# Masking 24 of the 80 exponentiated score tiles on GpSimd by an integer product, in a fused attention and expert kernel

## The chip, the cores and the metric

The kernel runs on one core of a Trainium2 chip. The metric is the time of one execution on the device in microseconds (us), the median over the runs. The engines are TensorE (PE in the profile, with its weight loads as PEld), VectorE (DVE), ScalarE (ACT), GpSimd (POOL) and the DMA issuer SyncE (SP).

## The reference

A cross-attention layer and a mixture of experts, in float32. `x` is 2 x 1024 tokens of width 256, the context has 154 rows for each batch, and there are 16 heads of width 16.

```python
q = (layernorm(x) @ Wq)                      # 16 heads of 16
attn = einsum('bhnd,bhmd->bhnm', q, k) * scale
attn = where(mask[:, None, :, :], neg, attn) # mask is (2, 1024, 154), one for all heads
attn = softmax1(attn)                        # softmax with one more zero logit
x = x + (einsum('bhnm,bhmd->bhnd', attn, v) @ Wproj + bproj)
x = x + moe(layernorm(x))                    # 8 experts, top 1, capacity 384, gelu
```

## The kernel before

**Tiling.** The 2048 tokens are cut into four chunks of 512 (two for each batch). The scores of a chunk are computed transposed, keys on the 128 partitions and 512 tokens along the free dimension. Each chunk has 20 score tiles of 128x512: two halves of the heads, and in each half ten units. Units 0 to 7 each hold one head against the first 128 keys; units 8 and 9 pack the 26 remaining keys of four heads each. `pt` is a ring of ten such tiles (`UN = 10`), so unit `u` of a half is written over unit `u` of the half before.

**One score tile.** `scores(c, i)` on PE first multiplies the transposed mask by an identity matrix into a PSUM bank (L1006), where the mask is 0 for a key that counts and -1e30 for one that doesn't, and then adds the keys times the queries (L1009; L1013 for the rest keys). The maximum of each head and token rides along as a further row of the queries. There are two PSUM banks for scores, so tile n waits for the exponential of tile n-2. `exponentials(c, i)` on ACT writes `pt` from the bank (L1385). `values(c, half, batch)` on PE multiplies `pt` by the values (L1030, L1033): batch 0 needs units 0 to 3, batch 1 units 4 to 7, batch 2 the rest.

**The maxima.** While chunk c has its scores, exponentials and values, chunk c+1 is scanned: 20 times PE computes a masked tile of untransposed scores (L969 and L970, L973 and L975) into one of two banks, and DVE takes its maxima (L1625, L1628). PE waits at scan n for the read of scan n-2. The last chunk has nothing to scan.

**The order.** Every engine works through the same list of steps in order. `schedule()` gives each step a slot; a chunk has 21 slots (`SLOTS`), one score tile to a slot for the first 20, and tables written out by hand (`SCANS_AT`, `VALUES_AT`, `DIVIDE_AT`, ...) place all others: scans, value batches, `divide` (DVE: transposes of the values' bank, L1648, reciprocal, product L1653, transpose back, L1660), `fold` (PE: output projection, L1107; DVE: sum and statistics), routing (`pick`, `place`, `slot`), and the preparation of chunks 2 and 3 (`stats`, `norm`, `turn`, `proj`, `mask`). Steps of one slot are sorted by a rank; scores come first.

**POOL in these chunks.** It makes small powers for the norms (L736, L786, L788), adds the projection's bias to `x` (L748, in `norm`), adds a bias to the router's side sums (L795), and in the step `spread` fills the values' and keys' buffers of the second batch (`fill_values`, `zero_keys`, `selectors`: L725, L726, L657, L658, L774, L777). In the same step DVE spreads the keys of the second batch over head blocks (L1615). After the attention comes a tail (the last fold, routing) and then the eight experts (L1241, L1259), where POOL subtracts weights (L846).

## Time and profile before

| | |
|---|---|
| median of 3 runs | 316.75 us (316.72 to 316.76) |
| the profiled execution | 316.55 us |
| its span, first to last instruction | 314.8 us |
| PE, DVE, ACT, POOL busy | 90%, 67%, 57%, 48% of the span |
| scores of chunks 0, 1, 2, 3 begin near | 38, 81, 115, 150 us |
| end of the last value batch | 174.3 us |
| experts' matmuls | 195.5 to 306 us |

The span is what the trace shows; the 1.75 us between it and the execution's own time lie outside the instructions. A matmul's recorded duration holds its wait in the pipeline, so what a matmul costs is read from the distance between the starts of matmuls that follow each other.

### The profile page before, as it was taken

The numbers are of one execution on the slowest core, as the hardware profiler recorded it, in microseconds if no ns is written. First come the engines' busy times: TensorE is split into PE (matmuls) and PEld (weight loads), VectorE is DVE, ScalarE is ACT, GpSimd is POOL, SyncE is SP. The second block draws the span as 40 slices with busy tenths as digits, with TensorE's granted clock in tenths as the row PEclk, the third lists the DMA queues.
The fourth block names the chain that finished last, engine by engine and source line by source line (L and its number), as shares of the span: only waits on it lengthen the run. The fifth ranks groups of instructions, "written<-read, shape, count | busy, mean of one in ns | idle before, by whom it ended". The sixth has DMA issues, their size and how long they took to land.

```text
span 314.8 us, 5552 instructions
## 1 busy us (share of the span) xinstructions
PE 281.8 (90%) x1846; PEld 198.4 (63%) x1846; DVE 210.4 (67%) x507; ACT 180.9 (57%) x336; POOL 151.4 (48%) x217
## 2 busy tenths in 40 slices
PE   1889799989999999999999912999999999999991
PEld 0636346454463536534443702999999999999991
DVE  2788185557897838877679762678674866373780
ACT  6443944745426634254836433589793979393970
POOL 6689994774014100000010047348989686838182
PEclk9999999999999999999999965799999999999999
DMA  7965179001380056000303666465566666630000
GB/s 244 267 154 128 24 166 300 4 2 46 80 186 0 1 172 168 0 3 17 123 2 134 234 174 213 101 237 176 178 191 222 193 213 162 221 93 19 25 23 13
DMA packets 31764, 38.63 MB, mean 123 GB/s; under 512 B 7107, under 2 KB 25047, under 8 KB 31729
## 3 DMA queue, kind: packets, MB, share of 16 engines
q1 hardware_dynamic: 29425, 33.05, 35.5%
q0 software_dynamic: 2304, 5.14, 5.7%
q8 instruction: 20, 0.33, 0.4%
q14 instruction: 15, 0.12, 0.1%
HBM read 24.93 MB, written 8.03 MB: 105 GB/s over the span
## 4 chain that ended last, share of the span: by engine, by line
PE 77%; DVE 8%; ACT 7%; DMA 3%; issue 2%; POOL 2%; POOLq 0%; ACTq 0%; DVEq 0%
PE bank L1241 15%; PE bank L1259 14%; PE bank L1006 6%; PE bank L1030 5%; PE bank L969 4%; PE bank L1009 4%; PE bank L970 4%; PE bank L1033 4%; PE bank L1107 4%; PE bank L903 3%; PE bank L1013 2%; PE bank L1220 2%; PE bank L893 2%; DMA xg<-rows,tok_load 1%; PE bank L975 1%
## 5 line engine op out<-in xcount | busy, mean ns | idle before, releaser
L1385 ACT ACTIVATE pt<-bank 128x512 f32<-128x512 f32 x80 | 46.5, 597 | 45.3 <-PE bank L1009 35.4
L1625 DVE TENSOR_REDUCE mx<-bank 128x4 f32<-128x512 f32 x64 | 41.8, 683 | 11.7 <-PE bank L970 11.2
L1532 ACT ACTIVATE h<-bank,b1T 128x256 f32<-128x256 f32 (+1 forms) x64 | 34.5, 539 | 23.2 <-PE bank L1241 21.5
L846 POOL TENSOR_TENSOR w_lo<-w_sb,w_hi 128x512 fp32r<-128x512 f32 x26 | 32.8, 1291 | 23.7 <-ACT w_hi L1539 23.7
L1259 PE MATMUL bank<-w_hi,h_hi 128*128 128x256 f32 x136 | 40.5, 298 | 0.2 <-DVE h_lo L1900 0.2
L1259 PE MATMUL bank<-w_hi,h_lo 128*128 128x256 f32 x136 | 38.3, 282 | 0.0
L1259 PE MATMUL bank<-w_lo,h_hi 128*128 128x256 f32 x136 | 38.3, 281 | 0.0
L786 POOL TENSOR_SCALAR var<-xr 128x1 f32<-128x1 f32 (+1 forms) x7 | 1.6, 226 | 73.6 <-DVE xr L1682 57.9
L1009 PE MATMUL bank<-qs,ks_main 128*128 128x512 f32 x64 | 36.2, 580 | 0.0
L970 PE MATMUL bank<-kd_hi,q_hi 128*128 128x512 f32 x64 | 35.0, 583 | 0.0
L1533 ACT ACTIVATE h_hi<-bank,b1T 128x256 fp32r<-128x256 f32 (+1 forms) x64 | 34.6, 540 | 0.0
L1900 DVE TENSOR_TENSOR h_lo<-h,h_hi 128x256 fp32r<-128x256 f32 (+1 forms) x64 | 29.3, 472 | 7.3 <-ACT h_hi L1533 6.4
L1006 PE MATMUL bank<-maskT,identb 128*128 128x512 bf16 x80 | 30.9, 386 | 1.5 <-ACT pt L1385 1.1
L853 POOL DMA_INDIRECT xg<-rows,tok_load x24 | 25.9, 1080 | 11.4 <-issue 7.0
L1241 PE MATMUL bank<-gT_hi,w_hi 128*128 128x256 f32 (+1 forms) x128 | 29.6, 314 | 0.8 <-ACT gT_hi L1505 0.8
L1241 PE MATMUL bank<-gT_lo,w_hi 128*128 128x256 f32 (+1 forms) x128 | 29.2, 310 | 0.0
L1241 PE MATMUL bank<-gT_hi,w_lo 128*128 128x256 f32 (+1 forms) x128 | 29.1, 309 | 0.0
L866 POOL DMA_INDIRECT out_dram<-xg,tok_store x24 | 25.2, 1051 | 7.6 <-issue 6.1
L969 PE MATMUL bank<-negm,identb 128*128 128x512 bf16 x64 | 24.9, 389 | 1.5 <-ACT q_hi L1331 1.0
L1259 PEld LDWEIGHTS bank<-w_hi,h_hi 128*128 128x128 f32 x136 | 25.9, 190 | 0.6 <-DVE h_lo L1900 0.6
L1259 PEld LDWEIGHTS bank<-w_lo,h_hi 128*128 128x128 f32 x136 | 25.7, 189 | 0.0
L1259 PEld LDWEIGHTS bank<-w_hi,h_lo 128*128 128x128 f32 x136 | 25.7, 189 | 0.0
(214 smaller groups left out, 620.3 us busy)
## 6 DMA issues: line engine op xcount, KB each, us to landing
w_sb<-in_L_ffn_w_dram SPq DMA_DIRECT2D x16, 1024.0 KB, 5.6
qs<-q_hi SPq DMA_DIRECT2D x32, 128.0 KB, 2.4
xr<-in_x_dram SPq DMA_DIRECT2D x4, 512.0 KB, 5.1
qs<-q_lo SPq DMA_DIRECT2D x16, 128.0 KB, 2.4
out_dram<-xr SPq DMA_DIRECT2D x4, 512.0 KB, 4.0
rows<-xr SPq DMA_DIRECT2D x3, 520.0 KB, 3.4
ks_main<-k_dram SPq DMA_DIRECT2D x12, 64.0 KB, 2.2
wkv_sb<-in_L_xattn_Wkv_dram SPq DMA_DIRECT2D x1, 512.0 KB, 5.1
```

The costliest lines, as they stand in the source:

```text
L846: p.tensor_tensor(w2_lo[e % 2][:, fs, :], w2_sb[e % 2][:, fs, :], w2_hi[e % 2][:, fs, :].bitcast(F32), ALU.subtract).then_inc(w2lo_made, 1)
L969: mm(ps[:, :], identb[:, :], m_, start=True, stop=False)
L970: ins = mm(ps[:, :], q_hi[c % 2][:, half, tok_], kd_hi[:, half, 4 * h4:4 * h4 + 4, 0:P], start=False, stop=True)
L1006: mm(ps[:, :], identb[:, :], maskT[c % 2][:, 0 if a is not None else 1, :], start=True, stop=False)
L1009: ins = mm(ps[:, :], ks_main[b][:, g, a, :], qs[c % 2][:, g, :], start=False, stop=True)
L1241: ins = mm(ps[:, 0:width], w_[s][:, k, chunk], g_[:, s, k, 0:width], start=(n == 0), stop=(n == 3 * KC - 1))
L1259: ins = mm(ps[:, 0:D], h_[:, f, tile_], w_[s][:, f, :], start=False, stop=(f == FC - 1 and n == 2))
L1385: a.activation(pt[:, n % UN, :], st_bank[n % 2][:, :], ACT.Exp, scale=SCALE).then_inc(exp_done, 1)
L1532: a.activation(h32[:, f % HB, 0:width], h_bank[f % 4][:, 0:width], ACT.Gelu, bias=b_)
L1533: a.activation(h_hi[:, f, 0:width], h_bank[f % 4][:, 0:width], ACT.Gelu, bias=b_).then_inc(h_made, 1)
L1625: v.tensor_reduce(mx[:, t, 4 * u:4 * u + 4], scan_bank(c, n)[:, :].rearrange("p (h m) -> p h m", h=4), AX_X, ALU.max).then_inc(scan_read, 1)
L1900: v.tensor_tensor(h_lo[:, f, 0:width], h32[:, f % HB, 0:width], h_hi[:, f, 0:width].bitcast(F32), ALU.subtract).then_inc(hlo_made, 1)
```

## The change

In chunks 1 and 2, for units 0, 1, 2, 4, 5 and 6 of both halves (`KEPT`, 12 tiles to a chunk, 24 in all), the mask's matmul is left out and the keys' matmul opens the bank. ACT takes the exponential of the unmasked score, and POOL then multiplies the tile's bits as 32-bit integers by 1 or 0, in place. The integers stand in `keepT`, which POOL makes once for each of the two chunks from the transposed mask. The value batches 0 and 1 of these chunks wait for POOL's product as well as for the exponential. The steps `fill_values`, `zero_keys` and `selectors` for the second batch leave the step `spread` for one of their own, `prepare`, five slots ahead of where `spread` now stands. Many slots in the tables change by one to ten; all sizes, all other instructions and their number stay.

```diff
-SCANS_AT = ([0, 0, 1, 1, 2, 2, 4, 4, 6, 6, 7, 8, 8, 10, 10, 13, 13, 15, 16, 17],
-            [0, 1, 3, 3, 4, 4, 5, 5, 6, 7, 7, 8, 9, 10, 12, 12, 15, 15, 16, 17],
-            [0, 0, 1, 2, 4, 4, 5, 5, 6, 6, 7, 8, 9, 10, 12, 13, 14, 15, 15, 16])
-VALUES_AT = ([4, 11, 11, 14, 18, 20], [7, 7, 10, 15, 20, 21], [5, 10, 10, 18, 20, 20], [8, 11, 11, 16, 20, 20])
-DIVIDE_AT = ([11, 14, 18], [11, 14, 15], [11, 19, 19], [12, 17, 21])
-LAST_DIVIDE_AT = ([20, 20, 22], [21, 21, 21], [21, 23, 25])
-FOLD_AT = ([24, 25, 26, 27], [24, 25, 27, 28], [25, 27, 30, 31])
+SCANS_AT = ([0, 0, 1, 1, 2, 2, 4, 4, 6, 6, 7, 8, 8, 9, 12, 13, 13, 15, 16, 17],
+            [1, 1, 3, 3, 4, 4, 5, 5, 6, 7, 7, 8, 9, 10, 12, 12, 13, 14, 16, 16],
+            [0, 0, 1, 2, 4, 4, 5, 5, 6, 6, 7, 8, 9, 10, 12, 13, 15, 15, 16, 16])
+VALUES_AT = ([4, 11, 11, 14, 19, 20], [7, 7, 10, 16, 20, 21], [4, 10, 10, 20, 20, 20], [7, 10, 11, 16, 23, 24])
+DIVIDE_AT = ([13, 13, 17], [11, 18, 19], [11, 21, 22], [11, 17, 21])
+LAST_DIVIDE_AT = ([21, 21, 23], [21, 21, 21], [23, 23, 24])
+FOLD_AT = ([24, 25, 26, 27], [24, 25, 26, 27], [26, 26, 29, 32])
...
-ROUTE_AT = (32, 30, 33)      KEYS_AT = 17   SPREAD_AT = 19   NORM_AT = (9, 9)    TURN_AT = (11, 13)  PROJ_AT = (19, 19)
+ROUTE_AT = (31, 29, 35)      KEYS_AT = 18   SPREAD_AT = 20   NORM_AT = (9, 10)   TURN_AT = (12, 11)  PROJ_AT = (13, 19)
-MAX_AT = (18, 19, 18)   PLACE_AT = (61, 70, 80)   SLOT_AT = (72, 75, 93)   FUSE_AT = 5
+MAX_AT = (18, 17, 18)   PLACE_AT = (61, 67, 80)   SLOT_AT = (75, 89, 91)   FUSE_AT = 10
-HIGH1_AT = (4, 4, 6, 6)   LOW1_AT = (7, 9, 15, 16)    ADD_AT = 23   SIDE_TURN_AT = (6, 15, 22)
+HIGH1_AT = (3, 4, 1, 6)   LOW1_AT = (10, 10, 24, 20)  ADD_AT = 25   SIDE_TURN_AT = (6, 16, 22)
+KEPT = ((), (0, 1, 2, 4, 5, 6, 10, 11, 12, 14, 15, 16), (0, 1, 2, 4, 5, 6, 10, 11, 12, 14, 15, 16), ())
+PREPARE_AT = 15
...
+            def keep(c):
+                pool.wait_ge(small_act, act_count(("maskT", c)))
+                if kept_count(2 * UN * c):
+                    pool.wait_ge(kept_made, kept_count(2 * UN * c))
+                p.tensor_scalar(keepT[:, :], maskT[c % 2][:, 0, :], 0.0, None, ALU.is_equal).then_inc(keep_made, 1)
+            def kept(c, i):
+                n = 2 * UN * c + i
+                if i == KEPT[c][0]:
+                    keep(c)
+                pool.wait_ge(keep_made, keep_count(c + 1))
+                pool.wait_ge(exp_done, n + 1)
+                p.tensor_tensor(pt[:, n % UN, :].bitcast(I32), pt[:, n % UN, :].bitcast(I32), keepT[:, :], ALU.mult).then_inc(kept_made, 1)
...
-                mm(ps[:, :], identb[:, :], maskT[c % 2][:, 0 if a is not None else 1, :], start=True, stop=False)
+                if i not in KEPT[c]:
+                    mm(ps[:, :], identb[:, :], maskT[c % 2][:, 0 if a is not None else 1, :], start=True, stop=False)
...
-                    ins = mm(ps[:, :], ks_main[b][:, g, a, :], qs[c % 2][:, g, :], start=False, stop=True)
+                    ins = mm(ps[:, :], ks_main[b][:, g, a, :], qs[c % 2][:, g, :], start=(i in KEPT[c]), stop=True)
...
+                if batch < 2 and KEPT[c]:
+                    pe.wait_ge(kept_made, kept_count(UN * hf + (4, 8)[batch]))
```

## Rows read from the trace of the kernel before

**Rows 1.** The page: busy time of the engines, and the busy tenths of 40 slices.
```profile
PE 281.8 (90%) x1846; PEld 198.4 (63%) x1846; DVE 210.4 (67%) x507; ACT 180.9 (57%) x336; POOL 151.4 (48%) x217
...
PE   1889799989999999999999912999999999999991
...
POOL 6689994774014100000010047348989686838182
```

**Rows 2.** The page: the chain that ended last, shares by engine.
```profile
PE 77%; DVE 8%; ACT 7%; DMA 3%; issue 2%; POOL 2%; POOLq 0%; ACTq 0%; DVEq 0%
```

**Rows 3.** Busy time in stretches: chunk 0, 1, 2, 3, and tail.
```profile
core 0: us, PE busy (x) PEld busy (x) DVE busy (x) ACT busy (x) POOL busy (x), PEclk, DMA share, GB/s
39.00:81.00 42.00, 40.54 (x254) 20.86 (x254) 27.46 (x48) 21.19 (x46) 25.43 (x58) 1.00 0.36 101
81.00:115.30 34.30, 34.07 (x172) 16.78 (x170) 26.45 (x67) 17.32 (x34) 5.29 (x8) 1.00 0.30 73
115.30:150.10 34.80, 34.55 (x220) 16.60 (x218) 27.51 (x70) 14.42 (x27) 1.51 (x3) 1.00 0.27 71
150.10:174.30 24.20, 23.00 (x153) 10.37 (x151) 18.42 (x61) 14.12 (x28) 1.27 (x2) 1.00 0.22 77
174.30:195.50 21.20, 8.57 (x66) 6.78 (x63) 12.06 (x56) 8.59 (x17) 8.88 (x14) 0.72 0.70 224
```

**Rows 4.** PE in order of time: scans and masked scores that follow each other.
```profile
107.24 0.39 PE L969 MATMUL bank<-negm,identb 128*128 128x512 bf16 x1
107.28 0.58 PE L970 MATMUL bank<-kd_hi,q_hi 128*128 128x512 f32 x1
107.71 0.39 PE L1006 MATMUL bank<-maskT,identb 128*128 128x512 bf16 x1
107.75 0.58 PE L1009 MATMUL bank<-qs,ks_main 128*128 128x512 f32 x1
108.17 0.39 PE L973 MATMUL bank<-negm,identb 128*128 128x512 bf16 x1
```

**Rows 5.** Busy time in shorter stretches inside chunks 1 and 2.
```profile
81.00:96.30 15.30, 15.18 (x75) 8.18 (x73) 14.61 (x40) 5.20 (x10) 1.28 (x2) 1.00 0.56 127
96.30:115.30 19.00, 18.89 (x98) 8.60 (x97) 11.84 (x28) 12.12 (x25) 4.01 (x6) 1.00 0.09 29
118.50:127.80 9.30, 9.30 (x66) 5.27 (x63) 8.81 (x20) 4.12 (x7) 0.25 (x1) 1.00 0.55 128
137.90:145.90 8.00, 8.00 (x43) 3.74 (x43) 7.23 (x13) 4.67 (x8) 0.00 (x0) 1.00 0.00 0
```

**Rows 6.** DVE in order of time: the last two steps of a `divide`.
```profile
144.35 0.69 DVE L1653 TENSOR_TENSOR attt<-ot,rz 128x512 f32<-128x512 f32 x1
145.13 0.71 DVE L1660 STREAM_TRANSPOSE att<-attt 128x512 f32<-128x512 f32 x1
```

**Rows 7.** Lines of POOL alone: durations ns min/median/max, first and last start us, forms.
```profile
L846 POOL TENSOR_TENSOR w_lo<-w_sb,w_hi x26: 1272/1290/1335, 208.8 to 299.9; 128x512 fp32r<-128x512 f32 x26
...
L716 POOL TENSOR_SCALAR negm<-mask_sb x4: 1488/1493/1532, 12.0 to 60.0; 128x512 bf16<-128x512 uint8 x4
...
L736 POOL TENSOR_TENSOR rstd<-var,neghalf x4: 1006/1047/1924, 6.6 to 96.4; 128x4 f32<-128x4 f32 x4
...
L738 POOL TENSOR_TENSOR std<-var,rstd x4: 198/204/838, 7.8 to 97.5; 128x4 f32<-128x4 f32 x4
```

**Rows 8.** ACT and POOL in order of time near the middle of chunk 1.
```profile
100.50 1.88 ACT L1385 ACTIVATE pt<-bank 128x512 f32<-128x512 f32 x3
...
100.67 2.80 POOL L748 TENSOR_TENSOR xr<-xr,bp_sb 128x256 f32<-128x256 f32 x4 [2.95 <-ACT xn L1339]
```

**Rows 9.** DVE and POOL in order of time where their operations overlap.
```profile
13.18 1.49 DVE L1615 TENSOR_TENSOR kd_hi<-k_hi,headsel 128x1280 fp32r<-128x1280 f32 x1
...
70.74 5.00 DVE L1615 TENSOR_TENSOR kd_hi<-k_hi,headsel 128x1280 fp32r<-128x1280 f32 x2
...
77.08 0.69 DVE L1592 TENSOR_TENSOR q_lo<-bank,q_hi 128x512 fp32r<-128x512 f32 x1 [1.34 <-PE bank L903]
...
32.73 0.61 POOL L777 CAST ks_rest<-pairsel 32x512 fp32r<-32x512 f32 x1
...
70.64 1.93 POOL L774 CAST ks_main<-pairsel 32x2048 fp32r<-32x2048 f32 x1
72.64 1.76 POOL L777 CAST ks_rest<-pairsel 32x512 fp32r<-32x512 f32 x1
```

**Rows 10.** Granted clock at the tail's end and the experts' start.
```profile
188.00:196.00 8.00, 1.56 (x6) 1.19 (x7) 1.40 (x4) 2.51 (x2) 6.24 (x6) 0.50 0.71 222
196.00:207.00 11.00, 11.00 (x75) 10.74 (x74) 8.12 (x20) 6.46 (x18) 3.06 (x4) 0.79 0.52 151
```

More of the change, by code:

```diff
@@ L112, in schedule @@
             at(SPREAD_AT, 10, "spread", 1, 0)
+            at(PREPARE_AT, 24, "prepare", 1, 0)
             at(TURN_W_AT[0], 17, "turn_w", 0, 0)
@@ L405, in build @@
         over = sa("over", [P, TT])
+        keepT = sa("keepT", [P, CH], I32)
         b2_left = ot[0:B2R, 0, 0:D]
@@ L457, in build @@
         mask_main_made = sem("mask_main_made")
+        keep_made, kept_made = sem("keep_made"), sem("kept_made")
         xn_dve, var_made, rstd1_made, aggr_made = sem("xn_dve"), sem("var_made"), sem("rstd1_made"), sem("aggr_made")
@@ L471, in unit_of, with kept_count, keep_count @@
             return (u // 4, u % 4) if u < 8 else (None, u - 8)
+        def kept_count(n):
+            return sum(2 * UN * c + i < n for c in range(NCH) for i in KEPT[c])
+        def keep_count(c):
+            return sum(bool(KEPT[i]) for i in range(c))
         def pv_batch_of(u):
@@ L804, in run @@
                         std_x1(c, i)
-                    if step == "spread":
+                    if step == "prepare":
                         fill_values(1)
```

60 lines of the change are left out of this document (34 added, 26 removed).

## The prediction

> **What bounds the kernel now.** I read the page first: PE is busy 90% of the span, and the only slices where it isn't nearly full are the start, the tail between attention and experts, and the end [rows 1]. POOL is nearly idle in exactly the slices of chunks 1 and 2. The chain that ended last lies on PE for 77% [rows 2]. A busy PE is not a PE at its peak, so I then took the stretches of the four chunks [rows 3]: in chunks 1 and 2 PE shows 34.07 of 34.30 us and 34.55 of 34.80 us busy, and DVE 26.45 and 27.51 us, that is 77% and 79%. POOL has 5.29 and 1.51 us. Last I looked at PE in order of time, to see whether the matmuls come at the engine's own pace or wait. Two pairs (a mask and a product each) start at 107.24 and 107.71 and the next at 108.17 [rows 4]: 0.93 us for four matmuls of 512 columns, 0.232 us each, without a hole. Chunks 1 and 2 are bound by PE. What the reader should also see is how near DVE is in some stretches: 14.61 of 15.30 us from 81.0 to 96.3, 8.81 of 9.30 us from 118.5 to 127.8, 7.23 of 8.00 us from 137.9 to 145.9, but only 11.84 of 19.00 us from 96.3 to 115.3 [rows 5]. Scans alternate between two banks, so PE can run only two scans ahead of DVE.
>
> **What is removed.** 24 mask matmuls of 512 columns. The recorded duration of 0.39 us holds the pipeline; the distance of starts gives 0.232 us [rows 4]. 24 x 0.232 = 5.6 us of PE in two stretches that PE bounds. Their weight loads overlap with matmuls and cost nothing. That is the most this part can give.
>
> **What of it arrives.** Where DVE is nearly full too, PE can gain only DVE's idle time. Before, the six removed tiles of chunk 1's first half fall into 81.0 to 96.3: 1.4 us of PE against 15.30 - 14.61 = 0.7 us of idle DVE; 0.7 arrives. Chunk 1's second half has 7 us of idle DVE: all of 1.4 arrives. Tile 0 of chunk 2 (near 115.0): 0.2. The five others of its first half fall into 118.5 to 127.8: 1.2 us against 0.5; 0.5 arrives. Its second half falls into 137.9 to 145.9: 1.4 us against 0.8 [rows 5]. But there the new tables move the product and the transposing back of `divide` from slots 19, 19 to 21, 22, out of the stretch, 0.69 + 0.71 = 1.4 us of DVE [rows 6], so I let all of 1.4 arrive. Sum: 0.7 + 1.4 + 0.2 + 0.5 + 1.4 = 4.2 us. The bounds are 3.6 us (nothing moved) and 5.6 us (the new slots take DVE's work out of every full stretch; chunks 1 and 2 have 15.1 us of idle DVE in sum [rows 3]).
>
> **What is added on POOL.** 24 products of 128x512 with two inputs in SBUF. No integer product of POOL is in the trace. The nearest row in shape is the subtraction L846, 1.29 us for 128x512 [rows 7]. That the operation matters on POOL is seen in two rows of one shape, 128x4: a power takes 1.05 us and a product 0.20 us [rows 7]. So I take 1.3 us, with 1.27 us as the lower end and a few times that as an upper end that I can't exclude. `keepT` twice, by the one-input L716: 1.49 us [rows 7]. Chunk 1: 12 x 1.3 + 1.5 + 5.3 = 22.4 us of POOL in a stretch of about 32; chunk 2: 15.6 + 1.5 + 1.5 = 18.6. POOL has room. As to delays: a tile's value batch comes well behind it. In the first half of chunk 1 a slot takes about 1.7 us (34.3 / 21 = 1.6 on the average), longer than a product of 1.3, so POOL keeps pace, and batches 0 and 1 both stand in slot 7, after tile 7. The tightest place is chunk 1, slots 10 to 16: POOL's order has tile 10, then `norm` for chunk 3 with 2.80 us of bias sums that wait for ACT [rows 8], then tiles 11 and 12, and batch 0 of the second half stands in slot 16. In the old time tile 10's exponential ends near 101.1 us [rows 8]; 1.3 us for its product, 2.8 us for the sums, 2.6 us for the two products give 107.8, against 107.7 for the end of slot 16's scan [rows 4], and three of the removed matmuls (0.7 us) lie between. So at most 0.8 us of wait, taken as 0.2. Behind this wait on PE stand all its later scans and scores, and DVE and ACT wait for those. The upper bound of the unknown price comes with the rivals.
>
> **What POOL does to DVE.** Here the trace shows something that speaks against the change. DVE's L1615 has two SBUF inputs. One took 1.49 us at 13.18, when POOL's overlapping work read little; the two at 70.74 took 5.00 us together, while POOL copied `pairsel` in two CASTs, and the second of these took 1.76 us where it had taken 0.61 us at 32.73 [rows 9]. Arithmetic: 5.00 - 2 x 1.49 = 2.0 us lost on DVE, 1.15 us lost on POOL; the operations stood behind each other. In chunks 1 and 2 DVE has about 20 operations with two SBUF inputs (products of `divide`, maxima, `pick`, `place`), and POOL will be reading SBUF 34 us of some 65. A meeting costs DVE half of 1.3 us on the average: 20 x 0.5 x 0.65 = 6.5 us on DVE at most, of which most falls where DVE has idle time, and the new tables keep the large product out of the slots 10 to 16 with POOL's bursts (slots 18 and 21). I charge the end with 0.3 us of chunk 1 (its `pick` in slots 10 to 12) and 0.2 us elsewhere.
>
> The Trainium skill, "SBUF — State Buffer", section "Who interferes with whom", says that a VectorE instruction with two SBUF inputs and a GpSimd one that reads SBUF exclude each other for the whole instruction, and that one with at most one SBUF input is not touched. The rows at 70.74 agree with it. By it the scans' reductions and the transposes, which read PSUM or one input, keep their pace.
>
> **What is moved.** `prepare` leaves DVE's `spread`, so the 2.0 us above come back on DVE before chunk 1. They are worth nothing at the end: DVE idles 1.34 us right behind, at 77.08, waiting for PE's projection [rows 9]. Without this cover they would be worth at most 2.0 us. The two CASTs now stand by slot 15, with POOL having nothing to hide. The other slots move work within chunks 0 and 3 whose PE is busy 40.54 of 42.00 and 23.00 of 24.20 us [rows 3]; what waits they mend or make I can't read from the old trace, and take as 0, between -1 and +2 us. Nothing is changed in the tail and in the experts; all of it, its loads too, starts from the last value batch and shifts.
>
> **The clock.** PE's granted clock is at half, 1.2 GHz, from the tail on, after PE has been idle, and full again a few microseconds after the experts' matmuls begin: 0.50 until 196.0, 0.79 in the 11 us after [rows 10], so 2 x 0.21 x 11 = 4.6 us more at half. An earlier start can meet its rise sooner or later; the whole stretch costs 4.6 / 2 = 2.3 us at most, and DVE's subtractions bound part of it. I take 0, and +-1 for the range. In chunks 1 and 2 PE stays over 90% busy, so I expect full clock.
>
> **Sum.** 4.2 - 0.2 - 0.5 = 3.5 us, and I round up to 4.0, because the slots were all placed for the lighter PE and part of the 1.4 us that I let go to DVE can come back. 316.55 - 4.0 = 312.55 us for the profiled execution, which stood 0.2 us under the median of its runs; so 312.7 us.
>
> **The rivals.**
> *DVE becomes the bound.* For it: the three full stretches, and the blocking by POOL at 70.74. If only the lower bound of 3.6 arrives and blocking takes 1 to 3 us of it, the gain is 0.6 to 2.6: 314.1 to 316.1. Against: 15.1 us of idle DVE. The rule of exclusion named above is the mechanism of this rival; by it alone, with all 6.5 us of meetings on DVE inside full stretches, it would go on to no gain. Chance 0.22 (of it 0.03 within 0.2% of before).
> *The integer product is slow, and POOL is the bound* (the one that ends slower). Place: chunks 1 and 2. POOL's sum is 24t + 3.0 + 6.8 against 69.1 us of stretch: slower than before from t = 2.5 us. At t = 3 us: 81.8 - 69.1 = 12.7 us more, 329. For it: the power's row, 5 times the product's. Against: a product of 4 columns is as short as any. Chance 0.13.
> *The slots give more.* Full 5.6 us, and waits of chunks 0 and 3 mended for 0.5 to 3: 308.3 to 310.7. For it: chunk 3 has 1.2 us and chunk 0 1.5 us of open PE idle, plus small holes. Chance 0.12.
> *The change does its part but nothing comes of it*, because waits for `kept_made` replace the matmuls, 5 us in sum: 316.75. Each value batch (8 of them) would have to wait 0.6 us; the slots leave more. Chance 0.04.
> *Forecast*, 311 to 314: chance 0.49.
>
> **Numbers.** Two runs of this kernel differ by under 0.02%; what a measurement can tell from no change is taken as 0.2%, 0.6 us. Faster: 0.49 + 0.12 + 0.19 = 0.80. Same: 0.03 + 0.04 = 0.07. Slower: 0.13. The range that leaves out the slow product (0.13) and the far end of the better slots (0.05) is 309.8 to 316.3; the forecast's own is 311.0 to 314.0.
>
> **What would show it.** L1006 counts 56 instead of 80. Chunks 1 and 2 together (69.1 us before) take about 65; chunks 0 and 3 as before within 1. POOL's new line has 24 operations at about 1.3 us; its two of `keepT` about 1.5. Waits of L1030's weight loads for POOL stay under 1 us in sum. L1615 goes back to 1.49 us. L1653 or the small operations of `pick` show single longer durations, up to 1.3 us more. DVE's share in chunks 1 and 2 rises above 80%. The prediction is wrong if the product takes over 2 us, if DVE is full with PE idle for more than 3 us in these chunks, or if chunk 0 or 3 change by more than 1.5 us.

## The result and the profile after

The changed kernel takes 318.15 us (median of 20 runs, 317.23 to 320.68) against 316.94 us of the kernel before, measured beside it (20 runs, 316.52 to 318.56). The ratio is 1.0034, with a 95% interval from 1.002 to 1.0048: slower by 1.2 us, where the prediction had it faster by 4. The profiled execution took 318.45 us; its span is 315.5 us.

The page of the changed kernel, to be laid beside [rows 1] and [rows 2] (busy time of the engines, the slices of PE and POOL, the chain that ended last by engine):

```profile
PE 279.0 (88%) x1809; PEld 197.6 (63%) x1822; DVE 212.2 (67%) x507; ACT 180.3 (57%) x336; POOL 183.5 (58%) x243
...
PE   1889799998997999999999713999999999999991
...
POOL 6689993792564935454010237157988786838262
...
q8 instruction: 19, 0.31, 0.4%
...
PE 70%; DVE 13%; ACT 7%; issue 4%; DMA 3%; POOL 2%; POOLq 0%; DVEq 0%; ACTq 0%
```

POOL has 32 us more, PE about 3 less. In the chain, PE's share falls from 77% to 70%, DVE's rises from 8% to 13%, and "issue", time in which an engine waits for nothing that the profile shows, from 2% to 4%. DVE and issue are where to look.

The stretches that answer to [rows 3], cut where the changed kernel's chunks begin:

```profile
core 0: us, PE busy (x) PEld busy (x) DVE busy (x) ACT busy (x) POOL busy (x), PEclk, DMA share, GB/s
39.00:81.00 42.00, 40.38 (x251) 20.92 (x254) 25.82 (x48) 21.07 (x46) 25.18 (x59) 1.00 0.34 97
81.00:116.00 35.00, 32.56 (x157) 16.19 (x160) 28.47 (x67) 17.36 (x34) 22.20 (x21) 1.00 0.36 90
116.00:149.50 33.50, 33.20 (x205) 16.01 (x207) 29.55 (x70) 14.06 (x27) 16.64 (x15) 1.00 0.27 67
149.50:172.95 23.45, 22.73 (x142) 10.04 (x143) 18.35 (x61) 13.89 (x28) 1.26 (x2) 1.00 0.20 68
172.95:195.30 22.35, 8.77 (x72) 7.01 (x72) 12.40 (x57) 8.59 (x17) 9.56 (x15) 0.75 0.72 218
```

DVE's busy time in chunks 1 and 2 rises from 26.45 and 27.51 to 28.47 and 29.55 us, though DVE has nothing new to do. In chunk 1 PE was open for 0.23 us and is now open for 2.44. The trace lacks the records of 13 mask matmuls (PE counts 1809 where PE's weight loads count 1822), so counts of L1040 are read from its loads; pad48 below, the same instructions with no record missing, is open for 2.43 us in chunk 1.

The new work on POOL (group of the line; busy, mean ns, idle before) is what the prediction said it would be, 24 products of 1.285 us:

```profile
L826 POOL TENSOR_TENSOR pt<-pt,keepT 128x512 int32<-128x512 int32 x24 | 30.4, 1285 | 25.6 <-ACT pt L1423 25.6
```

Where the time went, from the starts and ends of single instructions in both traces (us from the start of the span):

| point | before | after | difference |
|---|---|---|---|
| first exponential of chunk 0 | 39.41 | 39.45 | 0.04 |
| first exponential of chunk 1 | 81.44 | 81.25 | -0.19 |
| first exponential of chunk 3 | 150.51 | 149.77 | -0.74 |
| end of the last value batch | 174.32 | 172.92 | -1.40 |
| experts' first matmul | 195.55 | 195.26 | -0.29 |
| last expert but one, first matmul | 289.89 | 289.60 | -0.29 |
| last expert, first matmul | 299.21 | 300.11 | +0.90 |
| end of the span | 314.8 | 315.5 | +0.7 |
| the execution's own time | 316.55 | 318.45 | +1.9 |

So there are three losses behind an attention that ends only 1.4 us earlier: 1.1 us ahead of the experts, 1.2 us between the last two experts, and 1.2 us outside the span. Most of the first is not put down to the change: it is the gather of the first expert's rows, 5.42 us in this trace against 4.54 before, and a further execution of the same instructions (pad48 below) has nearly the old wait for it (4.9 us on DVE, 4.8 in the trace of before, where this one has 5.7). The other 0.2 us come with the new slots: from the last value batch to the issue of that gather it is 14.14 to 14.18 us in all eleven traces with the new tables, and 13.92 to 13.94 us in all five with the old. The second is in every profile of a kernel with this length of code on PE (after, pad48, norm_back, kept_only: 10.5 to 10.7 us from the last expert but one to the last, where it was 9.3), the third in all 20 runs of the changed kernel.

PE in order of time at the start of the last expert, of the changed kernel and then of the kernel before (L1295 is before's L1259, L1277 its L1241):

```profile
298.81 0.28 PE L1295 MATMUL bank<-w_hi,h_lo 128*128 128x256 f32 x1
300.11 0.48 PE L1277 MATMUL bank<-gT_hi,w_hi 128*128 128x256 f32 x2 [1.03 <-issue]
```

```profile
299.10 0.28 PE L1259 MATMUL bank<-w_hi,h_lo 128*128 128x256 f32 x1
299.21 0.44 PE L1241 MATMUL bank<-gT_hi,w_hi 128*128 128x256 f32 x2
```

The chain that ended last names it too: one of its pieces is

```profile
299.09 1.03 issue
```

PE waits for no semaphore there. What differs are the transfers of PE's own program. The trace has one of 16 KB for about every 10 us of experts: before at 283.4, 293.9, 299.4 and 304.9 us, after at 286.1, 297.5 and 301.2 us and then one at 317.4, behind the span. The page counts 19 of them inside, and 20 before. PE's compiled code is 3,008 bytes shorter, the length of 47 of its instructions (64 bytes each), so everything behind chunk 2 stands at another place within those 16 KB. These lengths are those of the compiled programs: pad47, block44 and slots_only below have the length of before again, and pad48, norm_back and kept_only have that of the changed kernel. The changed kernel's time outside the span is 2.4 to 3.0 us (median 2.66) in its runs; before it was 1.7 to 1.9 in all.

The second sight is DVE's. DVE, POOL and ACT of the changed kernel in order of time, at four places:

```profile
97.88 1.28 POOL L826 TENSOR_TENSOR pt<-pt,keepT 128x512 int32<-128x512 int32 x1 [0.41 <-ACT pt L1423]
98.21 0.18 DVE L1737 TENSOR_REDUCE lmax<-lg 128x4 f32<-128x32 f32 x1
98.42 0.78 DVE L1739 TENSOR_TENSOR below<-lg,lmax 128x32 f32<-128x32 f32 x1
99.13 0.15 DVE L1615 SCALAR_TENSOR_TENSOR nbias<-mv,rstd 128x4 f32<-128x4 f32 x1
99.31 1.58 ACT L1375 ACTIVATE xn<-xr,nbias,rstd 128x256 f32<-128x256 f32 x3 [1.58 <-DVE nbias L1615]
...
107.93 2.50 POOL L826 TENSOR_TENSOR pt<-pt,keepT 128x512 int32<-128x512 int32 x2
108.31 0.97 DVE L1673 TENSOR_TENSOR mxx<-mx,mxr 128x64 f32<-128x64 f32 x1
109.20 1.77 DVE L1691 TENSOR_TENSOR attt<-ot,rz 128x512 f32<-128x512 f32 x1
...
135.71 1.28 POOL L826 TENSOR_TENSOR pt<-pt,keepT 128x512 int32<-128x512 int32 x1 [1.83 <-ACT pt L1423]
135.75 1.26 DVE L1757 CAST before<-count 128x8 bf16<-128x8 f32 x1
...
142.77 2.53 POOL L826 TENSOR_TENSOR pt<-pt,keepT 128x512 int32<-128x512 int32 x2
143.71 0.43 DVE L1673 TENSOR_TENSOR mxx<-mx,mxr 128x64 f32<-128x64 f32 x1
144.07 1.27 DVE L1800 TENSOR_TENSOR lims<-onehot,limit 128x32 f32<-128x32 bf16 x1
```

`mxx` took 0.22 us before and takes 0.97, `below` 0.19 and takes 0.78, `attt` 0.69 [rows 6] and takes 1.77, the cast `before` 0.17 and takes 1.26, `lims` 0.15 and takes 1.27. Each meets one of POOL's products. `below` ends at 99.20 where the product ends at 99.16, `lims` at 145.34 where it ends at 145.30, `mxx` at 109.28 between the first and the second of two products (the pair ends at 110.43), and `attt`, which begins under the second, ends 0.54 us after it. The reduction L1737 at 98.21, with one input, is as fast as ever under the same product, and so are all reductions and transposes that meet one. But `before` is a cast with one input, and it too lasts until the product ends (136.99 and 137.01 us). With the second `mxx`, at 143.71, the excess over the usual times is 4.8 us in six meetings. The operation at 98.42 has a consequence on PE:

```profile
97.49 1.92 PE L1069 MATMUL bank<-pt,v_rest 128*32 128x512 f32 x16
99.35 0.49 PE L1043 MATMUL bank<-qs,ks_main 128*128 128x512 f32 x1
101.44 0.77 PE L926 MATMUL bank<-ident,xn 128*128 128x128 f32 x5 [1.60 <-ACT xn L1375]
```

PE turns the normed tokens of chunk 3 only after ACT has written `xn`, ACT waits for DVE's `nbias`, and `nbias` stands behind the blocked `below`.

### The profile page after: what moved, and what is told of

The parts are those of the page before. It is cut to its first block, busy times and chain, and to the rows that moved or that the text cites. A ratio compares the mean times of both kernels' runs of the same rounds, so it can differ in the third digit from the quotient of the medians.

```text
span 315.5 us, 5541 instructions
## 1 busy us (share of the span) xinstructions
PE 279.0 (88%) x1809; PEld 197.6 (63%) x1822; DVE 212.2 (67%) x507; ACT 180.3 (57%) x336; POOL 183.5 (58%) x243
## 4 chain that ended last, share of the span: by engine, by line
PE 70%; DVE 13%; ACT 7%; issue 4%; DMA 3%; POOL 2%; POOLq 0%; DVEq 0%; ACTq 0%
PE bank L1277 15%; PE bank L1295 14%; PE bank L1043 4%; PE bank L1066 4%; PE bank L1002 4%; PE bank L1003 4%; PE bank L1143 4%; PE bank L1069 3%; PE bank L936 3%; PE bank L1040 3%; PE bank L1047 2%; DVE mx L1663 2%; PE bank L1256 2%; DMA xg<-rows,tok_load 2%; PE bank L926 2%
## 5 line engine op out<-in xcount | busy, mean ns | idle before, releaser
L826 POOL TENSOR_TENSOR pt<-pt,keepT 128x512 int32<-128x512 int32 x24 | 30.4, 1285 | 25.6 <-ACT pt L1423 25.6
L1295 PE MATMUL bank<-w_hi,h_hi 128*128 128x256 f32 x136 | 40.4, 297 | 0.1
L1295 PE MATMUL bank<-w_hi,h_lo 128*128 128x256 f32 x136 | 38.3, 282 | 0.0
L1295 PE MATMUL bank<-w_lo,h_hi 128*128 128x256 f32 x136 | 38.3, 281 | 0.0
L1043 PE MATMUL bank<-qs,ks_main 128*128 128x512 f32 x64 | 33.8, 543 | 0.1
L1277 PE MATMUL bank<-gT_hi,w_hi 128*128 128x256 f32 (+1 forms) x128 | 29.7, 315 | 1.8 <-issue 1.0
L1277 PE MATMUL bank<-gT_lo,w_hi 128*128 128x256 f32 (+1 forms) x128 | 29.3, 311 | 0.0
L1277 PE MATMUL bank<-gT_hi,w_lo 128*128 128x256 f32 (+1 forms) x128 | 29.2, 311 | 0.0
L1295 PEld LDWEIGHTS bank<-w_hi,h_hi 128*128 128x128 f32 x136 | 25.9, 190 | 0.3 <-DVE h_lo L1938 0.3
L1295 PEld LDWEIGHTS bank<-w_lo,h_hi 128*128 128x128 f32 x136 | 25.7, 189 | 0.0
L1295 PEld LDWEIGHTS bank<-w_hi,h_lo 128*128 128x128 f32 x136 | 25.7, 189 | 0.0
L1277 PEld LDWEIGHTS bank<-gT_hi,w_hi 128*128 128x128 f32 x128 | 22.0, 199 | 2.4 <-issue 2.4
```

Source lines behind the costliest of these rows:

```text
L826: p.tensor_tensor(pt[:, n % UN, :].bitcast(I32), pt[:, n % UN, :].bitcast(I32), keepT[:, :], ALU.mult).then_inc(kept_made, 1)
L1043: ins = mm(ps[:, :], ks_main[b][:, g, a, :], qs[c % 2][:, g, :], start=(i in KEPT[c]), stop=True)
L1277: ins = mm(ps[:, 0:width], w_[s][:, k, chunk], g_[:, s, k, 0:width], start=(n == 0), stop=(n == 3 * KC - 1))
L1295: ins = mm(ps[:, 0:D], h_[:, f, tile_], w_[s][:, f, :], start=False, stop=(f == FC - 1 and n == 2))
```

## The experiments

The first four take the change apart; the others follow what they left open. Ratios are to the kernel before, measured beside each run. The attention is compared by the distance from chunk 1's first exponential to the end of the last value batch, called stretch A: 92.88 us before, 91.67 after. It repeats well: the three traces with the work of before have 92.87 to 92.91 us, the four of the changed kernel and its copies with other code lengths (after, pad48, pad47, block44) 91.67 to 91.69. A hole on PE is told below, where the text and not a line gives it, as the distance between the starts of two matmuls less the usual distance; the idle time in the lines, which starts from a modelled end, is 0.15 to 0.3 us less.

**1. The new slots without the products (slots_only).**

```diff
 KEPT = ((),
-        (0, 1, 2, 4, 5, 6, 10, 11, 12, 14, 15, 16),
-        (0, 1, 2, 4, 5, 6, 10, 11, 12, 14, 15, 16),
+        (),
+        (),
         ())
```

> The changed kernel with no tile kept for GpSimd: all 80 score tiles get the mask matmul, all slots as changed. Theory 1 (the new slots cost, the product gains): slower than the changed kernel by 1 to 4 us, that is 319 to 322 against 317 of before, and the hole of 1.8 us ahead of the turning of x in chunk 1 stays. Theory 2 (GpSimd's products block VectorE, the slots are good): within 1 us of before or faster, near 316, because no product blocks VectorE; the hole at the turning shrinks by the 0.6 us that one blocked operation of pick cost.

Measured: 317.08 us, ratio 1.001 (1.0002 to 1.0019). Stretch A is 93.18 us, no DVE operation is lengthened, PE's code has the length of before, the last expert starts 9.32 us after the one before it, and 1.7 to 1.8 us lie outside the span. The slots alone cost 0.2 to 0.3 us. They aren't neutral inside: chunks 1 and 2 lose 0.97 us, chunk 0 gains 0.25 and chunk 3 gains 0.66. A hole of 1.1 us ahead of the turn L926 is already there, so the blocked `below` only widens it.

**2. The products in the old slots (kept_only).**

```diff
-NORM_AT = (9, 10)    TURN_AT = (12, 11)    PREPARE_AT = 15
+NORM_AT = (9, 9)     TURN_AT = (11, 13)    PREPARE_AT = 19
... (and SCANS_AT, VALUES_AT, DIVIDE_AT, FOLD_AT and the rest as before)
```

> The kernel before with its own slots, and the 24 products on GpSimd instead of the 24 mask matmuls. Theory 1: 3 to 4 us under before, near 313.5, since the slots of before have no hole ahead of the turning. Theory 2: 0 to 2 us under before, with single VectorE operations of two inputs up to 1.3 us longer and about 4 us more of TensorE idle in chunks 1 and 2 than before.

Measured: 321.4 us (318.38 to 324.27), ratio 1.0129 (1.0092 to 1.0166), of six executions. Their times lie far apart: the three with the longest spans (319.2, 319.9 and 321.8 us) show a mean granted clock of 0.957 to 0.960, the other three (315.9, 317.0 and 318.7 us) 0.969 to 0.973. The profiled one took 318.84 us and is of the second kind. The wait that the prediction looked for at the tightest place is here and has its full size, because the value batch stands in slot 15 (PE and then POOL in order of time):

```profile
105.30 0.58 PE L1003 MATMUL bank<-kd_hi,q_hi 128*128 128x512 f32 x1
107.87 1.06 PE L1066 MATMUL bank<-pt,v_main 128*32 128x512 f32 x8 [1.99 <-issue]
...
103.32 0.73 POOL L763 TENSOR_TENSOR xr<-xr,bp_sb 128x256 f32<-128x256 f32 x1
104.01 6.68 POOL L826 TENSOR_TENSOR pt<-pt,keepT 128x512 int32<-128x512 int32 x5
```

The five products run without a pause from the end of the norm's bias sums at 104.0. The batch needs the first three; 104.01 + 3 x 1.285 = 107.87, the time at which it starts. The profile puts the wait to "issue", but it ends with the third product. The last expert is late here as well (10.5 us), and 1.8 to 3.0 us lie outside the span.

**3. Norm and turn of chunk 3's tokens in their old slots (norm_back).**

```diff
-NORM_AT = (9, 10)
-TURN_AT = (12, 11)
+NORM_AT = (9, 9)
+TURN_AT = (12, 13)
```

> The changed kernel with two slots put back as they were: norm for chunk 3 in slot 9 instead of 10, its turning in slot 13 instead of 11. Theory 1: the hole of 1.8 us ahead of the turning closes and the kernel is 1.3 to 1.8 us faster than the changed one. Theory 2: the hole only moves, since the blocked operations stand elsewhere too: under 0.7 us faster.

Measured: 317.82 us, ratio 1.0039 (1.0021 to 1.0058). The hole ahead of L926 is gone, and three smaller ones (0.47, 0.38 and 0.69 us of idle in the profile, where the first had 1.60) stand elsewhere; the span is 314.8 us. The last expert comes 10.7 us after the one before it, and 1.9 to 2.9 us lie outside the span. Stretch A is 91.29 us, 0.4 us less than in the changed kernel. So the 1.8 us hole was not what made the kernel slow.

**4. 48 empty instructions at the head of PE's program (pad48).**

```diff
+            for _n in range(48):
+                pe.nop()
```

> The changed kernel with 48 empty instructions at the head of TensorE's program, as many as the 24 removed matmuls with their weight loads, where TensorE waits for the first loads anyway. Theory 3 (the wait of 1.03 us ahead of the last expert, put down to no releaser, is fetching of instructions, and depends on where the code stands): the wait goes, 1 us faster than the changed kernel. Rival: it is bound to the branch or to a load, and stays at 1.0 us; the time stays too.

Measured: 317.94 us, ratio 1.0057 (1.0031 to 1.0082). It says nothing on the position: the compiler left the empty instructions out, and this is the changed kernel once more. It is of use as a second trace of it: 10.56 us to the last expert, 1.9 to 2.8 us outside the span, but the gather ahead of the experts at its normal 4.9 us.

**5. 47 semaphore increments at the same place (pad47).** They are instructions that stay, 64 bytes each, on a semaphore that nobody waits for. They take 0.15 us each and end at 8.0 us; PE's first matmul comes at 8.2 us instead of 5.9, and the first exponential of chunk 0 at 40.62 instead of 39.45. (The 4,000 bytes in the expectation are a miscount; the compiled code is 3,008 bytes shorter, and the 47 increments make it as long as before.)

```diff
+            for _n in range(47):
+                pe.sem_inc(padding, 1)
```

> The changed kernel with 47 semaphore increments of a semaphore that nobody reads at the head of TensorE's program, about as many instructions as TensorE lost by the change (4,000 bytes less code). The empty instructions of pad48 left TensorE's number of instructions in the trace as it was, so pad48 was the changed kernel again. Theory 3 (fetching of instructions): the 16 KB instruction transfers return to the places of before, the wait of 1.0 us ahead of the last expert goes, no transfer comes behind the span, and the time is 1 to 2.2 us under the changed kernel, near 316. Rival: wait and time stay.

Measured: 316.42 us, ratio 0.9977 (0.9967 to 0.9987). With more instructions and the same work the changed kernel is 1.7 us faster. The last expert starts 9.32 us after the one before it, 1.7 to 1.9 us lie outside the span, the transfers of code stand at 293.8, 299.6 and 305.4 us again, and the page counts 20:

```profile
q8 instruction: 20, 0.33, 0.4%
```

DVE's lengthened operations are all still there (4.8 us). So two causes are apart: what POOL does to DVE, and where the code lies. The following runs keep the code in place.

**6 and 7. POOL writes without reading (write_only_pad), and POOL does nothing (free_pad).** Both leave the mask of the 24 tiles out of the computation. Tokens then go to other experts, whose part of the time is not comparable (320.73 and 320.68 us in all); only stretch A is read.

```diff
-                p.tensor_tensor(pt[:, n % UN, :].bitcast(I32), pt[:, n % UN, :].bitcast(I32), keepT[:, :], ALU.mult).then_inc(kept_made, 1)
+                steps.up(p.memset(keepT[:, :], 0))
+                steps.settle()
+                steps.up(p.memset(keepT[:, :], 0))
+                steps.settle()
+                p.memset(keepT[:, 0:160], 0).then_inc(kept_made, 1)
... (free_pad instead:)
+                pool.engine_nop().then_inc(kept_made, 1)
```

> As pad47, but each of the 24 products is replaced by three fills of keepT, which write SBUF and read none, of nearly the product's length; the mask of the 24 tiles is left out. Theory 2 (a GpSimd operation that reads SBUF and a VectorE operation with two SBUF inputs exclude each other): the single long operations of VectorE (up to 1.1 us over their usual time, 3.7 us in sum) are gone, and the last value batch ends 1 to 3 us sooner than in pad47. Rival (waits for the products on the path of the values): VectorE's times are normal but the last value batch ends where it does in pad47.

> As pad47, but GpSimd does nothing in place of the 24 products than to raise the semaphore; the mask of the 24 tiles is left out. It shows the most that removing the 24 matmuls can give with these slots. Theory 2: as write_only_pad within 0.5 us. Rival (waits for the products): clearly sooner than write_only_pad. Theory 4 (VectorE and the order bound the chunks, and the matmuls' 5.6 us never arrive): the last value batch ends under 3 us sooner than in the kernel before.

Measured: stretch A is 91.69 us with the products (pad47), 90.52 with three fills in each product's place (0.53, 0.52 and 0.23 us, 1.28 in sum) that only write, 90.33 with nothing on POOL, and 93.18 with the mask matmuls (slots_only). Without work on POOL no DVE operation is lengthened. With the fills one is, the cast `before`, which lasts until the fill that it meets has ended (135.41 and 135.44 us); all with two inputs in SBUF are as short as ever:

```profile
134.89 0.52 POOL L829 MEMSET keepT<- 128x512 int32 x1 [1.80 <-issue]
134.98 0.46 DVE L1766 CAST before<-count 128x8 bf16<-128x8 f32 x1
```

Therefore: leaving 24 matmuls out is worth 93.18 - 90.33 = 2.85 us, waiting for POOL costs 90.52 - 90.33 = 0.19 us, and what the products do beyond such fills, the reading of SBUF, costs 91.69 - 90.52 = 1.17 us. The smallest of the three, 0.19, is still clear of the 0.04 us by which stretch A differs between traces of the same work.

Why 2.85 and not 5.6 shows in PE's cadence without the masks, here of free_pad (L1046 is the keys' matmul; compare its neighbours with [rows 4]):

```profile
104.61 0.40 PE L1046 MATMUL bank<-qs,ks_main 128*128 128x512 f32 x1
104.84 0.39 PE L1005 MATMUL bank<-negm,identb 128*128 128x512 bf16 x1
104.88 0.58 PE L1006 MATMUL bank<-kd_hi,q_hi 128*128 128x512 f32 x1
105.31 0.89 PE L1046 MATMUL bank<-qs,ks_main 128*128 128x512 f32 x2
106.03 0.39 PE L1005 MATMUL bank<-negm,identb 128*128 128x512 bf16 x1
```

Two keys' matmuls now follow each other from 105.31 to 106.03, 0.72 us for two, where 2 x 0.232 would be 0.46. The weight load of the second says why:

```profile
105.69 0.19 PEld L1046 LDWEIGHTS bank<-qs,ks_main 128*128 128x128 f32 x1 [0.42 <-ACT pt L1426]
```

It waits for the exponential of two tiles before to leave the bank, to which PE comes sooner without the mask, and the load, of 0.19 us, stands behind that wait. With a mask ahead, the load that waits is the identity's, 0.10 us, and the keys' load lies beside the mask's matmul. That the longer load makes the difference is argued from these rows, not shown by a run. In slots_only the same two tiles, with masks, take 0.93 us (106.00 to 106.93), so here two removed matmuls are worth 0.21 us instead of 0.46. Tile by tile, each with the distances of starts to its two neighbours, chunks 1 and 2 of free_pad and slots_only differ by about 3.5 us over the 24 tiles: 0.21 to 0.24 us where the tile stands between scans, 0.12 to 0.13 where it follows a value batch or where its neighbour has no mask either, and nothing for tiles such as the one at 99.65. These sums are estimates from the two traces. The remaining 0.7 us down to 2.85 appear in other matmuls and are not placed.

**8. Old norm and turn with the code in place (norm_back_pad).** The edits of 3 and 5 together.

> norm_back (norm for chunk 3 in slot 9, its turning in slot 13) with the 47 increments of pad47. Theory 1 and 3 together: 0.3 to 0.8 us faster than pad47, faster than before by 0.3 to 0.5%. Rival: as pad47, the hole at the turning only moved, as the trace of norm_back has it in three smaller holes.

Measured: 315.85 us, ratio 0.9963 (0.9948 to 0.9978), stretch A 91.31 us, 0.38 us less than pad47.

**9. The kernel before with 209 increments behind a branch (before_jump209).** The condition of the branch could be seen to be false when the kernel was compiled, and the block was dropped.

```diff
+            with pe.If((tiles_code & 3) > JT):
+                for _n in range(209):
+                    pe.sem_inc(padding, 1)
```

> The kernel before, its work untouched, with a block of 209 instructions in TensorE's program that is jumped over, put in the wait between tail and experts (TensorE idles there for over 5 us). 209 = 256 - 47: behind the block, the code stands to the 16 KB transfers (256 instructions of 64 bytes, an estimate from the transfer size) as in the changed kernel. Theory 3: the last expert starts 10.5 us after the one before it instead of 9.3, and the execution's time exceeds the span by more than 2.3 us instead of 1.8: 1 to 2.2 us slower than before, 318 to 319. Rival (those 2 us come from something else that the change does): as before, within 0.3 us.

Measured: 317.17 us, ratio 0.9997 (0.9985 to 1.001). It is the kernel before against itself but for one instruction, and it decides nothing; 12 makes the trial properly.

**10. The products in the old slots with the code in place (kept_only_pad).** The edits of 2 and 5 together.

> kept_only (all slots of before, 24 products on GpSimd) with the 47 increments. Theory 3: 1.2 to 2.2 us under kept_only, which was 321.4. Theory 1b (in the slots of before a value batch in slot 15 of chunk 1 waits for the products that stand behind the bias sums): the hole of 2.15 us ahead of the values stays, and the kernel is 0.5 to 2.5 us slower than pad47, 317 to 319. Rival: as fast as pad47, 316.4, the new slots did nothing.

Measured: 317.56 us, ratio 1.0017 (0.9997 to 1.0037), where the same work stood at 1.0129 without the increments: 3.6 us by the ratios. The position of the code can't be charged with all of it. The hole ahead of the value batch stays (2.16 us), and in this trace the granted clock falls behind it to half, from 108.3 to 111.7 us, after a stretch in which PE was busy for 1.41 of 3.40 us (kept_only_pad):

```profile
core 0: us, PE busy (x) PEld busy (x) DVE busy (x) ACT busy (x) POOL busy (x), PEclk, DMA share, GB/s
105.00:108.40 3.40, 1.41 (x10) 0.37 (x10) 3.33 (x6) 0.40 (x1) 3.40 (x3) 0.99 0.00 0
108.40:112.00 3.60, 3.60 (x11) 2.09 (x10) 2.41 (x4) 1.20 (x2) 3.44 (x4) 0.54 0.00 0
```

Stretch A is 94.08 us here and 92.53 in the trace of kept_only, which has the same hole and keeps its clock; all of the 1.55 us arise between 108 and 113 us. No other trace of this study has such a fall inside the attention. The low mean clock of three executions of kept_only, and of one of twelve here (0.959, span 318.6 us), speaks for more of them in executions that were not traced. So a long wait on PE has a second price in some executions, and the comparison of kept_only with kept_only_pad is not a clean measure of either. Against pad47, whose only difference are the slots, the new slots are worth 1.1 us with the products, part of it this clock, and cost 0.2 to 0.3 without them.

**11. The bias sums of chunk 3 moved to chunk 3 (late_sums).** To norm_back_pad, POOL's 2.8 us of sums leave chunk 1, the tightest place for the products.

```diff
+SUMS_AT = 2
+            at(t0 + SUMS_AT, 25, "sums", 3, 0)
```

> norm_back_pad with GpSimd's four bias sums for chunk 3 (2.8 us) taken out of norm and put into slot 2 of chunk 3, where it is idle. Theory 2: the products of tiles 11 to 16 of chunk 1 end 2.8 us sooner, and neither the maxima's sum nor the product of divide meets them: VectorE's 1.1 + 1.1 us of excess go, the hole of 0.9 us ahead of the maxima's turning closes, and the kernel is 0.4 to 1.2 us faster than norm_back_pad (315.85), near 315.2. Rival: the meetings only move to other operations; within 0.3 us of norm_back_pad.

Measured: 316.13 us, ratio 0.9961 (0.9946 to 0.9975), as norm_back_pad. Chunk 1 ends 0.87 us earlier, and chunk 2 gives it back, where PE is held up because `mxx` now falls under two products (DVE, POOL and PE in order of time):

```profile
141.56 2.52 POOL L832 TENSOR_TENSOR pt<-pt,keepT 128x512 int32<-128x512 int32 x2
142.81 1.35 DVE L1683 TENSOR_TENSOR mxx<-mx,mxr 128x64 f32<-128x64 f32 x1
144.22 0.60 PE L1026 MATMUL bank<-ident,mxx 128*16 128x128 f32 x4 [1.03 <-DVE mxx L1683]
```

0.22 us of work take 1.35, and PE waits for it. Chunk 3, which now has the sums, is 0.27 us longer besides. The meetings move with any shift of one engine's work against the other's.

**12. The kernel before, nothing but its experts' code moved (before_block206).** All work and all slots are those of before. The branch is never taken, but its condition hangs on a value that is loaded at run time.

```diff
             tiles_code = pe.value_load(more[0:1, 0:1], min_val=0, max_val=4 ** E - 1)
+            with pe.If(tiles_code > 4 ** E - 2):
+                for _n in range(206):
+                    pe.sem_inc(padding, 1)
```

> The kernel before, with all its work and all its slots, and a block of 206 semaphore increments behind a branch in TensorE's program, ahead of the experts, that is never taken at run time. The block lengthens TensorE's code by 13,376 bytes (206 increments and the branch), so that the experts' code stands where the changed kernel has it, one instruction transfer of 16,384 bytes later. The position theory (what the changed kernel loses behind the attention comes from where TensorE's code lies against the 16 KB instruction transfers): the attention as before, the last expert starts 10.5 us after the one before it instead of 9.3, the time outside the span is 2.4 us or more instead of 1.75, and the median is 318 to 319 us, ratio 1.004 to 1.007. The rival (the loss comes from something else in the changed kernel, such as the earlier start of the tail, and the 47 increments healed it by chance): 9.3 us, 1.75 us, ratio within 0.2% of one.

Measured: 320.4 us, ratio 1.0125 (1.0096 to 1.0153). The attention ends as before (174.08). The last expert starts 10.68 us after the one before it, and 2.4 to 2.6 us lie outside the span (median 2.50):

```profile
300.44 0.28 PE L1260 MATMUL bank<-w_hi,h_lo 128*128 128x256 f32 x1
301.92 0.48 PE L1242 MATMUL bank<-gT_hi,w_hi 128*128 128x256 f32 x2 [1.20 <-issue]
```

It is slower than was expected by some 1.5 us. In the trace they lie in the gather ahead of the experts: DVE waits 6.3 us for it instead of 4.8. An instruction transfer of 16 KB stands in that stretch (184 to 196 us, at 191.8), where the traces of before, after, pad47 and block44 have none. That it is the block's own, and that it lengthens the gather, is argued from this one trace, and a rival stands open: the trace of the changed kernel has a long gather too (5.7 us) without such a transfer. As in the changed kernel, one transfer comes behind the span, at 319.2 us; the page counts 20 inside, because this program is longer by nearly one. From the query of 184 to 196 us:

```profile
q8 instruction: 1, 0.02, 0.5%
```

**13. The changed kernel with the experts' code moved back (block44).** As 12, with `range(44)`, in the changed kernel.

> The changed kernel with a block of 44 semaphore increments behind a branch that is never taken, placed in TensorE's program ahead of the experts. With the branch it is 3,008 bytes, the length of the 47 instructions that the change removes, so the experts' code stands where the kernel before has it, and nothing is done at run time but the branch. The position theory: as with the 47 increments at the head, 316.4 us, ratio 0.997 to 0.999, 9.3 us from the last expert but one to the last, 1.8 us outside the span. The rival (the increments at the head helped in another way, by what they do at run time or by shifting the attention's code as well): 317.5 to 318.5 us, ratio 1.002 to 1.005, and 10.5 us.

Measured: 315.62 us, ratio 0.9952 (0.9939 to 0.9965); 9.32 us to the last expert, 1.7 us outside the span. The hole is gone (PE in order of time, at the last expert):

```profile
298.21 0.28 PE L1296 MATMUL bank<-w_hi,h_lo 128*128 128x256 f32 x1
298.32 0.45 PE L1278 MATMUL bank<-gT_hi,w_hi 128*128 128x256 f32 x2
```

The lengthened operations of DVE are unchanged (4.8 us), and so is stretch A (91.68 us). It is faster than pad47 by 0.8 us, which therefore lie outside stretch A; whether the increments at the head cost them by running, or by moving the code, was not tried.

**14. Both mended (norm_back_block44).** The edits of 3 and 13 together.

> The changed kernel with two edits that the runs point to: the norm and the turn of chunk 3's tokens in chunk 1's old slots (9 and 13 instead of 10 and 11), and the untaken block of 3,008 bytes ahead of the experts in place of increments that run. With the increments at the head this order stood at 0.9963 of the kernel before. If the block does all that the increments did and the increments themselves cost something at the start: 0.993 to 0.996, 315 to 315.6 us. If the two edits don't add up: as the block alone, 0.995 to 0.997. In both, 9.3 us from the last expert but one to the last and 1.8 us outside the span.

Measured: 315.54 us, ratio 0.9945 (0.9925 to 0.9965). It can't be told from block44: the 0.37 us by which stretch A is shorter (91.31 against 91.68) are too little for the whole time. These two are the fastest kernels of the study, 1.4 and 1.5 us faster than before.

## Why the prediction was wrong

The prediction said 312.7 us, a change of -4.0. The measurement says +1.2. The step that gave it the wrong sign is the sentence at the end of **What is moved**: "Nothing is changed in the tail and in the experts; all of it, its loads too, starts from the last value batch and shifts." It is wrong twice. PE's code in the experts stood elsewhere, which is the large part; and the new tables do change the tail, whose routing steps have other slots (one of them moves by 14, not by ten at most), for 0.2 us.

**The code's position, taken as 0, is worth +2.6 us.** No work in the experts was changed, but 47 instructions were taken out ahead of them. block44, with the length put back by a block that never runs, stands at 0.9952 where the changed kernel stands at 1.0034: 0.0082 x 317 = 2.6 us, and by the two intervals between 1.7 and 3.5. 1.2 us of it are the hole ahead of the last expert and 0.9 us the median time outside the span (2.66 against 1.75); the rest isn't placed. That the position alone does it, whatever the change, is shown by before_block206, which makes the same hole and the same long time outside the span with the work of before; slots_only has the changed slots and before's length of code, and has neither. The time outside the span doesn't hang on the length alone: with the changed length it was as short as before in 6 of 28 executions (1.84 to 1.89 us, in pad48, norm_back and kept_only), and in none of the changed kernel's 20. How the late transfer stalls PE at that very expert, and what the time outside the span consists of, isn't shown.

**What arrives of the removed matmuls: 4.2 us predicted, 2.85 measured** (slots_only against free_pad). This is the term of the prediction's sum that was mis-sized most. The prediction's "Their weight loads overlap with matmuls and cost nothing" was true of the masks' own loads and overlooked what the masks covered, as the trace of free_pad shows for some of the tiles: the keys' weight load and part of the wait for the bank. Its lower bound of 3.6 us allowed only for a full DVE and was no lower bound.

**POOL blocking DVE: 0.5 us predicted, 1.17 measured** (pad47 against write_only_pad). The mechanism was the right one and the size half. The rule quoted in the prediction from the Trainium skill, "SBUF — State Buffer", section "Who interferes with whom", agrees with the runs for operations with two SBUF inputs: they last until POOL's product ends, reductions with one input don't lengthen, and under a POOL that only writes the operations with two inputs don't lengthen either. But the prediction left out a condition of the section, which frees operations with one input only "outside the 2-port perf modes" and says that a copy, a cast or a `tensor_scalar` can enter these and then block as a whole. The cast `before` agrees with that: 1.26 us instead of 0.17 under a product, and 0.46 under a fill that only writes. So does the `tensor_scalar` `low` in late_sums, 0.75 instead of 0.17 us under one of POOL's bias sums. Six meetings make 4.8 us of excess, of which 1.17 reach the end. The prediction looked for them at `attt` and `pick`; `before` is of `pick`, `lims` is not, and the dearest per microsecond of work was `mxx`, 0.22 us of DVE for which PE stands and waits, as late_sums shows.

**Waits for the products: 0.2 us predicted, 0.19 measured.** The tightest place was named rightly. The size is luck in part: it was taken as a quarter of a bound of 0.8 us without a reason. In the old slots it costs 2.16 us (kept_only_pad).

**The slots of chunks 0 and 3, taken as 0:** they gain 0.25 and 0.66 us; chunks 1 and 2, in which the prediction credited the new slots with making room, lose 0.97 (slots_only).

**Smaller steps.** The masks' weight loads count 56, as predicted. Chunks 1 and 2 together take 68.5 us instead of 65, and DVE's share in them is 85%, above 80% as predicted. DVE's key product (L1653, L1615 before) is back at its undisturbed time:

```profile
L1653 DVE TENSOR_TENSOR kd_hi<-k_hi,headsel 128x1280 fp32r<-128x1280 f32 x4 | 5.9, 1484 | 0.1
```

The clock in chunks 1 to 3 is full, as before, and plays no part in the changed kernel. At the start of the experts it costs nothing either: from the experts' first matmul to that of the last expert but one it is 94.3 us in the trace of the changed kernel, where half clock lasts 5.9 us into them, and in that of block44, where it lasts 3.5 us.

**The price of the product, 1.3 us predicted, is 1.285.** The rival of the slow product, with its chance of 0.13, was the only one that ended slower; the kernel did end slower, by a mechanism that none of the rivals held. Rounding 3.5 up to 4.0 had no reason behind it that the runs bear out.

The sum with measured terms: -2.85 for the matmuls, +0.19 of waits, +1.17 of blocking, +0.3 of slots: -1.2 us. It must give the change of stretch A, since the terms are the steps between its traces. Chunk 0 (-0.25) and the tail (+0.2) leave it there, against -1.4 us measured for block44 with its code in place. With +2.6 us of position it is +1.4; measured +1.2. The rival "DVE becomes the bound", 314.1 to 316.1 us, would have held the kernel without the position's part, with blocking in its range (1 to 3 us) and less than its 3.6 us arriving.

## What to carry to other kernels

When a change takes instructions out of a long unrolled program, the stages behind it can change though nothing in them was touched. A hole that the profile puts to "issue" and an instruction transfer more or less inside the span are the signs, and a block that never runs, of the removed length, tells the two effects apart. A matmul that is removed is worth its cadence only if it covered nothing: ask what its successor's weight load and bank wait lay under. And when POOL is given work that reads SBUF, list DVE's short operations with two SBUF inputs, and the casts, for which another engine waits, since each of them can last as long as POOL's. Last, before two runs are compared, look at the granted clock behind every long wait of PE: in kept_only_pad a fall of the clock behind one cost 1.55 us.

## What was not expected of the hardware

The position of PE's code against its 16 KB transfers made 2.6 us of 317 in the changed kernel; it also moved the time outside the span, which no instruction accounts for, from 1.75 to about 2.5 us. The integer product of 128x512 on POOL takes 1.285 us, as long as the float subtraction of the same shape (1.290). The one-input `tensor_scalar` that makes `keepT` (128x512, int32 from bf16) takes longer, 1.51 us; the second of the two took 1.75, where it met DVE's `attt`, so POOL pays for a meeting too. A cast with one input was blocked by POOL's product and even by a fill (0.17 us became 1.26 and 0.46). A semaphore increment on PE costs 0.15 us.
